# A feed-forward, retention and feed-forward block: routing by blocks, one stage per round, units without rows first, output products in turn over two column quarters

## The edit

Within the attention, routing goes by blocks of 512 tokens (half a quarter) instead of quarters. The functions `stats_block`, `rows_block`, `turn_block`, `choose_quarter` and `place_quarter` say in which round which stage of which block is done: statistics of block b in round 2b + 4, rows in 2b + 5, transposes and logits in 2b + 6. Seven blocks have their rows written within the attention (six before), six are turned and routed there as before; the placing of quarter 2 moves from behind the last round into it. In the second feed-forward layer the last quarter starts one unit earlier, and `unit_tables` one unit earlier.

The unit numbers in the constant table are reversed, so that units without rows come first. A table `wait_of` gives each unit the value of the semaphore `units_ready` that its load waits for: 2f + 1 (tables made) without rows, 2f + 2 (all scatters over, raised by GpSimd before it sends its first results) with rows. All loads still wait for the padding.

The output products of four heads go in the order 0, 2, 1, 3, so that neighbours lie in two different column quarters by turns.

The diff, cut to its core:

```diff
...
@@ -166,11 +170,15 @@
         self.t, self.f, self.s, self.r, self.rows = t, f, t["s"], t["r"], t["rows"]
         self.scattered = t["scattered"][f]
 
-    def stats(self, dve, chain, k):
-        row_stats(dve, chain, self.t["x"], self.r["m"], quarter_tiles(k))
-
-    def scale(self, pool, k):
-        row_scale(pool, self.t, self.r["m"], quarter_tiles(k), self.f * QUARTERS + k + 1)
+    def scaled(self, b):
+
+        return b // 2 + 1 if self.f == 0 else QUARTERS + b + 1
+
+    def stats(self, dve, chain, tiles):
+        row_stats(dve, chain, self.t["x"], self.r["m"], tiles)
+
+    def scale(self, pool, tiles):
+        row_scale(pool, self.t, self.r["m"], tiles, self.scaled(tiles.start // UT))
 
     def ids(self, pool, k):
 
...
@@ -354,7 +362,8 @@
         chain.then(dve.tensor_tensor(row_left[:, :], row_left[:, :], passed[:, :, EXPERTS - 1], ALU.mult))
         chain.then(dve.tensor_tensor(row_f[:, :], row_f[:, :], row_left[:, :], ALU.add))
         dve.tensor_copy(r["row_of"][:, :], row_f[:, :])
-        dve.tensor_copy(r["fill_row"][:, :], next_row[:, :]).then_inc(self.s["experts_done"], 1)
+        dve.tensor_scalar(r["wait_of"][:, :], passed[:, :, EXPERTS - 1], -1.0, 2.0 * self.f + 2.0, ALU.mult, ALU.add)
+        dve.tensor_copy(r["fill_row"][:, :], next_row[:, :]).then_inc(self.s["units_ready"], 1)
 
 
 def run_steps(eng, step):
@@ -391,8 +400,8 @@
         self.t, self.f, self.s, self.c, self.r = t, f, t["s"], t["c"], t["r"]
         self.routing = Routing(t, f)
         self.scattered, self.y_rows = t["scattered"][f], t["y_rows"][f]
-        self.late = ((2, 0), (3, 3)) if f == 0 else ((3, 1),)
-        self.tables_at = 5 if f == 0 else 3
+        self.late = ((2, 0), (3, 3)) if f == 0 else ((3, 0),)
+        self.tables_at = 5 if f == 0 else 2
 
     def need(self, eng, name, value):
         past(eng, self.s, self.f, name, value)
@@ -423,10 +432,12 @@
             need(sp, "tail_kept", u - 1)
             need(sp, "x_turned", u - 1)
             first = sp.value_load(r["row_of"][0:1, bass.ds(u, 1)], min_val=0, max_val=PAD_UNIT + UNIT)
+            ready = sp.value_load(r["wait_of"][0:1, bass.ds(u, 1)], min_val=1, max_val=4)
+            sp.wait_ge(s["units_ready"], ready)
             sp.dma_start(c["unit_rows"][p][:, :, :], scattered[bass.ds(first, UNIT), :]
                          .rearrange("(t p) c -> p t c", p=P)).then_inc(s[f"rows_loaded{p}"], 16)
 
-        need(sp, "experts_done", 1)
+        need(sp, "units_ready", 1)
         for u in range(2):
             load_w1(u, u)
             load_w2(u, u)
@@ -439,7 +450,6 @@
                          t["a"]["padding"][fill:fill + UNIT, :].rearrange("(p j) c -> p j c", p=P)
                          ).then_inc(s["filled"], 16)
 
-        need(sp, "scattered", 16 * TOP * TILES)
         need(sp, "filled", 16 * EXPERTS)
         sp.wait_ge(s["pads_filled"], 32)
         for u in range(2):
@@ -460,6 +470,9 @@
 
     def send_units(self, pool):
         t, s, c = self.t, self.s, self.c
+        self.need(pool, "scattered", 16 * TOP * TILES)
+        self.need(pool, "units_ready", 1)
+        pool.memset(t["ready"][:, :], 0.0).then_inc(s["units_ready"], 1)
         need, y_rows = self.need, self.y_rows
         number = t["number"]
 
@@ -668,7 +681,9 @@
             p = like % 2
             for quarter, first in self.late:
                 if like == first:
-                    routing.first_rows(dve, 2 * quarter)
+                    if self.f == 0:
+                        routing.first_rows(dve, 2 * quarter)
+                    need(dve, "rows_first", 2 * quarter + 1)
                     routing.first_rows(dve, 2 * quarter + 1)
             for k in range(CHUNKS):
                 if like < UNITS:
@@ -725,11 +740,31 @@
     return values[:, c, :, :, :].rearrange("p h j v -> p h (j v)").rearrange("p h (k v) -> p h k v", v=VD)[:, :, 0:4:3, :]
 
 
-HIDDEN = ((0, 6), (1, 10), (2, 14))
-
-
-def block_tiles(j):
-    return slice(j * UT, (j + 1) * UT)
+def event(like, first):
+
+    b = (like - first) // 2
+    return b if (like - first) % 2 == 0 and 0 <= b < BLOCKS - 1 else None
+
+
+def stats_block(like):
+    return event(like, 4)
+
+
+def rows_block(like):
+    return event(like, 5)
+
+
+def turn_block(like):
+    b = event(like, 6)
+    return b if b is not None and b < BLOCKS - 2 else None
+
+
+def choose_quarter(like):
+    return like // 4 - 2 if like in (8, 12, 16) else None
+
+
+def place_quarter(like):
+    return like // 4 - 2 if like in (9, 13, 17) else None
 
 
 def block_in(like):
...
@@ -909,14 +943,15 @@
                 pool.tensor_tensor(sum_terms[:, :], q_all[:, :], key_sums[:, :], ALU.mult
                                    ).then_inc(s["sum_terms_done"], 1)
             scatters(like, 1)
+            j = stats_block(like)
+            if j is not None:
+                routing.scale(pool, block_tiles(j))
+                if j % 2:
+                    routing.ids(pool, j // 2)
             if 1 <= like <= BATCH:
                 scale(0, 2 * b - 1)
             if block_in(like):
                 row_scale(pool, t, m, block_tiles(block_in(like)), block_in(like) + 1)
-            for quarter, first in HIDDEN:
-                if like == first:
-                    routing.scale(pool, quarter)
-                    routing.ids(pool, quarter)
 
         for b in range(BATCH + 2):
             step(b, b)
@@ -953,7 +988,7 @@
 
                 pe.matmul(out_bank[1][:, first // 8, :], state[:, first:first + 8, :].rearrange("p h v -> p (h v)"),
                           q_dec[q][:, :], start=True, stop=False, skip_group_check=True)
-            for h in range(first, first + 4):
+            for h in (first, first + 2, first + 1, first + 3):
                 quad, half = h // 2 % 4 * 32, h // 8
                 last = pe.matmul(out_bank[c][quad:quad + 32, half, :], values[q][:, c, h // 2, h % 2, :],
                                  probs[:, c, h, :], start=c == 0 and h % 2 == 0, stop=h % 2 == 1,
...
@@ -1016,13 +1050,12 @@
                 values_and_gates(0)
             if mid:
                 score_pair(0, 2, b, q)
-                for quarter, first in HIDDEN:
-                    if b in (first + 1, first + 2):
-                        pe.wait_ge(s["heads_kept"], (b - 1) * CH)
-                        routing.turn(pe, 2 * quarter + b - first - 1, route_bank)
-                    if b == first + 4:
-                        pe.wait_ge(s["heads_kept"], (b - 1) * CH)
-                        routing.place(pe, quarter, route_bank)
+                if turn_block(b) is not None:
+                    pe.wait_ge(s["heads_kept"], (b - 1) * CH)
+                    routing.turn(pe, turn_block(b), route_bank)
+                if place_quarter(b) is not None:
+                    pe.wait_ge(s["heads_kept"], (b - 1) * CH)
+                    routing.place(pe, place_quarter(b), route_bank)
             if new:
 
                 pe.wait_ge(s["parts_done"], 2 * b + 1)
...
@@ -1056,6 +1088,9 @@
                 pe.wait_ge(s["state_kept"], b)
                 pe.wait_ge(s["q_dec_done"], b)
                 outputs(1, 0, b, q)
+            if not mid and place_quarter(like) is not None:
+                pe.wait_ge(s["heads_kept"], (b - 1) * CH)
+                routing.place(pe, place_quarter(like), route_bank)
             if old:
                 pe.wait_ge(s["gated_done"], b - 1)
                 if mid:
@@ -1095,8 +1130,6 @@
 
         for b in range(BATCH + 2):
             step(b, b)
-        pe.wait_ge(s["heads_kept"], BATCH * CH)
-        routing.place(pe, HIDDEN[-1][0], route_bank)
 
     def scalar(act):
         def normalise_batch(b, p):
@@ -1148,18 +1181,20 @@
             if 2 <= like:
                 keep_heads(1, b - 1, p)
                 square(1, b - 1, p)
-            for quarter, first in HIDDEN:
-                if like == first + 1:
-                    routing.act_rows(act, 2 * quarter, 0, t["s"]["rows_first"])
+            if place_quarter(like) is not None:
+                routing.tanh(act, place_quarter(like))
+            if rows_block(like) is not None:
+                routing.act_rows(act, rows_block(like), 0, t["s"]["rows_first"])
+            if rows_block(like - 1) is not None:
+                routing.act_rows(act, rows_block(like - 1), 1, t["s"]["rows_second"])
             if like < BATCH:
 
                 act.wait_ge(s["q_all_done"], b + 1)
                 wait_past(act, s["scored"], (b - 1) * (CH * HEAD_GROUPS))
                 act.copy(q_hi[:, :], q_all[:, :]).then_inc(s["q_high"], 1)
                 spread_out(spread_hi[p], q_all)
-            for quarter, first in HIDDEN:
-                if like in (first + 1, first + 2):
-                    routing.keep_turned(act, 2 * quarter + like - first - 1, route_bank)
+            if turn_block(like) is not None:
+                routing.keep_turned(act, turn_block(like), route_bank)
             if like < BATCH:
```

(80 more changed lines are left out.)

2 lines of the change are left out of this document (1 added, 1 removed).

## The computation

```python
x = x + 0.5 * ffn(layernorm(x))       # shared expert + 2 of 8 experts by router
x = x + attn(layernorm(x))            # 16 heads, decay mask, group norm, silu gate
x = x + 0.5 * ffn(layernorm(x))       # the same weights

# ffn: D 128, hidden 512
logits  = xf @ router_w.T + router_b;  routing = softmax(logits)
sel_w, sel_idx = top_k(routing, 2);    sel_w = sel_w / sel_w.sum(-1)
out = shared(xf) + sum over the two chosen of sel_w * expert(xf)
expert(x) = gelu(x @ w1.T + b1) @ w2.T + b2

# attn: qk = (rotated q) (rotated k) * mask;  qk = qk / clip(|qk.sum(-1)|, 1)
# out = qk @ v;  normed per head of 16;  (silu(g) * out) @ Wo + bo
```

## Where the time went without the edit

| | kernel before |
|---|---|
| median of three runs | 915.08 us |
| profiled execution, time / span | 921.1 us / 919.3 us |
| TensorE busy | 750.2 us (82%) |
| VectorE busy | 710.6 us (77%) |
| ScalarE busy | 510.5 us (56%) |
| GpSimd busy | 525.1 us (57%) |
| mean granted clock of TensorE | 0.869 |
| first load of a routed unit's rows issued | 116.7 us |
| attention's output products | 318.2 to 647.4 us |

### Its profile

One profiled execution on the slowest core, in us unless ns is written; L12 is line 12 of the kernel. 1 busy time (PEld: TensorE's weight loads), 2 busy tenths in 40 slices (PEclk: granted clock), 3 DMA queues, 4 the chain that ended last, 5 costly groups with the idle time before them and its releaser, 6 DMA issues.

```text
span 919.3 us, 16699 instructions
## 1 busy us (share of the span) xinstructions
PE 750.2 (82%) x4344; PEld 570.9 (62%) x4344; DVE 710.6 (77%) x1881; ACT 510.5 (56%) x1102; POOL 525.1 (57%) x541
## 2 busy tenths in 40 slices
PE   3688479999990898988997899879498799999940
PEld 3577358888870556655665566556376688888830
DVE  5888759999982588896776688665588799999934
ACT  2555258988970444453552446333364488989840
POOL 1777705666675254765544777576584316767670
PEclk9998879999995589997795799687589899999975
DMA  8011635565634000000000000000012545655519
GB/s 299 32 53 50 188 86 158 163 169 156 166 89 147 18 24 23 3 1 1 1 2 0 16 13 16 7 18 19 15 43 77 157 112 156 168 160 166 154 46 280
DMA packets 67850, 79.40 MB, mean 86 GB/s; under 512 B 8881, under 2 KB 49969, under 8 KB 67377
## 3 DMA queue, kind: packets, MB, share of 16 engines
q1 hardware_dynamic: 57808, 58.11, 22.5%
q0 software_dynamic: 9984, 20.60, 6.6%
HBM read 56.00 MB, written 28.00 MB: 91 GB/s over the span
## 4 chain that ended last, share of the span: by engine, by line
PE 52%; POOL 14%; DVE 13%; issue 12%; DMA 4%; ACT 3%; SPq 1%; POOLq 0%; DVEq 0%; ACTq 0%
PE m_bank L63 9%; PE m_bank L65 9%; PE m_bank L64 9%; POOL scattered L316 7%; PE r_score L944 5%; PE r_out L958 4%; POOL r_o_rstd L866 3%; POOL y_rows L474 2%; PE m_bank L527 2%; PE m_bank L536 2%; DVE r_probs L1229 2%; DVE m_h_lo L688 1%; DMA y_rows<-m_y,number 1%; DMA last_y<-y_rows 1%; PE r_turn L1064 1%
## 5 line engine op out<-in xcount | busy, mean ns | idle before, releaser
L474 POOL DMA_INDIRECT y_rows<-m_y,number x184 | 191.3, 1040 | 62.6 <-issue 62.0
L688 DVE TENSOR_TENSOR m_h_lo<-m_h,m_h_hi 128x512 fp32r<-128x512 f32 x248 | 171.6, 692 | 3.4
L606 ACT ACTIVATE m_h<-m_bank,bias_of 128x512 f32<-128x512 f32 x184 | 128.6, 699 | 42.6 <-PE m_bank L65 39.6
L678 DVE CAST m_h_hi<-m_h 128x512 fp32r<-128x512 f32 x248 | 111.7, 451 | 26.0 <-ACT m_h L606 25.4
L1229 DVE TENSOR_TENSOR r_probs<-r_score,r_mask 128x512 f32<-128x512 f32 x128 | 87.7, 687 | 47.5 <-PE r_score L944 46.3
L866 POOL TENSOR_TENSOR r_o_rstd<-r_o_var,r_power 128x16 f32<-128x16 f32 x32 | 93.1, 2910 | 47.6 <-DVE r_o_var L1268 47.4
L316 POOL DMA_INDIRECT scattered<-late_rows,place x64 | 68.0, 1063 | 32.5 <-issue 18.8
L63 PE MATMUL m_bank<-m_x_hi,m_w_hi 128*128 128x512 f32 x184 | 80.9, 440 | 2.8 <-DVE m_x_lo L647 2.8
L958 PE MATMUL r_out<-r_probs,r_values 128*32 128x128 f32 x1024 | 81.3, 317 | 0.0
L316 POOL DMA_INDIRECT scattered<-rows,place x64 | 65.6, 1025 | 24.7 <-issue 16.2
L65 PE MATMUL m_bank<-m_x_hi,m_w_lo 128*128 128x512 f32 x184 | 73.2, 398 | 0.0
(11 more groups left out here) (225 smaller groups left out, 1879.2 us busy)
## 6 DMA issues: line engine op xcount, KB each, us to landing
m_unit_rows<-scattered SPq DMA_DIRECT2D x46, 260.0 KB
m_w_raw<-in_experts SPq DMA_DIRECT2D x46, 258.5 KB
m_w_raw<-in_experts SPq DMA_DIRECT2D x46, 256.0 KB, 2.7
scattered<-in_padding SPq DMA_DIRECT2D x16, 260.0 KB
y_in<-y_rows SPq DMA_DIRECT2D x16, 256.0 KB, 3.9
last_y<-y_rows SPq DMA_DIRECT2D x8, 512.0 KB, 7.4
y_rows<-m_y,number POOLq DMA_INDIRECT x184
x<-in_x SPq DMA_DIRECT2D x4, 512.0 KB, 5.6
```

The costliest lines, as they stand in the source:

```text
L474: pool.indirect_dma_start(y_rows, bass.IndirectOffsetOnAxis(ap=number[p][:, j:j + 1], axis=0), c["y"][p][:, j, :], None).then_inc(s[f"y_se ...
L606: act.activation(c["h"][:, k, :], up_bank[k][:, :], ACT.Gelu_apprx_tanh, bias=bias).then_inc(s["gelu_done"], 1)
L678: dve.tensor_copy(c["h_hi"][:, p, k, :], c["h"][:, k, :]).then_inc(s["h_high"], 1)
L688: dve.tensor_tensor(c["h_lo"][:, p, k, :], c["h"][:, k, :], c["h_hi"][:, p, k, :].bitcast(F32), ALU.subtract).then_inc(s["h_split"], 1)
```

## On the chip

Faster: a run takes 4.0% less time than it did.

The changed kernel takes 879.10 us (median of 4 runs, 875.05 to 883.46) against 914.87 us before: a ratio of 0.960 (95% interval 0.955 to 0.966), 35.8 us less. The two profiled executions have spans of 919.3 and 881.6 us, 37.7 us apart; they lie 6.2 and 4.4 us over the medians (921.1 and 883.5 us as device times), so a difference between two traces is a little off that of the medians.

A forecast was written before the change was run, and what follows sets the result against it. The prediction took TensorE to bound most stretches, with only the gaps in its work to win. Its terms, 9 + 4 + 8 + 4 = 25 us, took 915 to 890 us, 8 in 10 between 873 and 904.

The forecast's parts named there:

- the attention's waits: Attention rounds: most of TensorE's 11.8 us waiting for rows goes, as rows are written a round ahead; 9 us counted.
- the output products: Output products: alternating quarters let them overlap by a sixth, 13 us of TensorE time; 4 us counted.
- the end of the attention: End of attention: placement products and tables move under the wait for GpSimd's powers, and statistics halve; about 4 us.
- the routed units: Start of routed units: first loads move up by perhaps 5 us, the second gap of 3.5 us goes; 8 us counted.
- way to the slower side: Routing in nearly every round multiplies short waits; clock stays low over two more 20 us stretches: 927 us, slower 0.04.

## Afterwards

### Why the prediction was right, and where it was not

The forecast was 890 us with a range of 873 to 904; the kernel took 879.1 us, 35.8 us less than before. The direction and the range held. Of the four terms that made up the forecast's 25 us, the one for the attention's waits was far too small, the one for the output products came to nothing, the one for the end of the attention was about right, and of the one for the routed units the larger part came to nothing. That the sum held is in part luck: terms that did not come were made good by one that was worth more than three times what was counted.

**Main cause.** The attention gave 29.6 of the 37.7 us between the two profiled executions, and what gave it is when the routing's stages are done within the attention. In the kernel before, the routing's statistics (VectorE), the rows' powers (GpSimd, behind another power of 2.9 us), the normed rows (ScalarE) and their transposes (TensorE) followed each other with no slack over the end of a round, 8.4 us from the start of the statistics to ScalarE's inputs. TensorE waited 2.9, 4.2 and 4.7 us for it, and its clock was granted at half speed behind each wait, for 16 us behind the first and for some 4 and 3 us behind the others. The change puts a round between the stages, and it puts the rows' powers ahead of the other power. Two single edits of the kernel before show that this matters: with the transposes of two of the three quarters a round later it took 12.7 us less than its own runs of before by the median of all its ten runs, and 15.6 less without the three longest; with only GpSimd's two powers exchanged it took 903.4 us, 10.4 less. From the other side, the changed kernel with the stages tight again, eight tiles of statistics in a piece and the powers last took 897.5 us, 18.4 more than the change.

**The attention's waits: right in kind, mis-sized.** The forecast took 11.8 us of TensorE's waits for normed rows as all that the attention could give, and counted 9. The waits did go, all of them, but they are the smaller part of what came. Between the first and the last of the sixteen sums, one for each sequence, TensorE did nearly the same number of matmuls before and after (window; length, TensorE, weight loads, VectorE, ScalarE, GpSimd, granted clock, DMA share, GB/s; first before, then after):

```profile
349.50:660.00 310.50, 267.25 (x1974) 181.72 (x1973) 227.68 (x654) 132.98 (x335) 189.39 (x166) 0.82 0.03 10
```
```profile
349.60:630.50 280.90, 250.46 (x1981) 169.72 (x1979) 233.79 (x694) 134.68 (x339) 196.25 (x178) 0.89 0.04 11
```

TensorE's idle time fell from 43.3 to 30.4 us, 12.8 less, and its busy time by 16.8 us, at a granted clock of 0.89 against 0.82. So the step that failed is the size of the attention's term: the 16.8 us of busy time were not in it. The forecast used the clock only in its way to the slower side, not in the sum. In one round this is seen closely: in the kernel before with GpSimd's two powers exchanged, a round that lost a wait of 2.9 us became 6.3 us shorter.

Only two levels stand behind these means, 1.2 and 2.4 GHz: right behind the first wait of the kernel before four transposes take 1.09 us, and 0.66 us where the wait is gone. The lower level then stayed for 16.3 us:

```profile
426.50:442.80 16.30, 16.28 (x89) 11.27 (x91) 8.41 (x18) 5.32 (x14) 5.72 (x7) 0.50 0.00 1
```

The Trainium skill, TensorE: Matmul & The Clock Gate, Part 1, says that "the default state is throttled, and activity releases the throttle". The trace agrees in that the clock, full ahead of the wait, was at half behind it and came back while TensorE worked; how long that took differs widely, 16.3 us of work here and some 4 us behind the second wait.

That the clock alone makes up the difference between wait and gain is read from these windows, not shown by a run that holds one of them fixed. Nor are the waits for rows the only gaps with low clock behind them: the two longest stretches at half clock before, 24 and 21 us, stand behind other gaps of 1.8 to 2.8 us. With the powers exchanged the clock was low behind the same gaps for some 7 us each. Whether the rows' waits had a part in that, or one execution differs so from another, stays open.

**Not in the forecast at all: the order on GpSimd.** The forecast spoke of ScalarE's rows as if they were late because of the round they stood in. Put back into the round of the transposes alone, in the changed kernel, they cost nothing (879.7 us). What made them late was also what stood ahead of them: in the kernel before, the rows' power moved ahead of the heads' power on GpSimd brought TensorE's waits for rows from 11.8 down to 4.2 us and the time down by 10.4.

**The output products: wrong.** The forecast gave 4 us to products in two column quarters by turns, on the condition that they overlap by a sixth. Undone alone in the changed kernel, the order made 879.6 us against 879.1, and a group of eight records takes 0.63 us in the new order and 0.64 in the old. The Trainium skill, TensorEngine Tiling (Array Packing), Key Properties, says that different tiles can load weights and multiply in parallel; no run here shows a gain of the new order over the old, which already went through two column quarters in four heads.

**The end of the attention: right, slightly large.** 4 us were counted for moving quarter 2's placement away from there and for halved statistics; from the last sum to the last layer's first product the time fell from 6.4 to 3.0 us, 3.4 less. The placement is gone from there, and the statistics take 0.88 us for four tiles where they took 1.56 for eight, as the chain of waits after shows:

```profile
631.01 0.88 DVE m_stats L71 x4
```

**The routed units: 8 counted, about 5 came, the larger part of the count not at all.** The forecast was right that the padding, not the scatters, holds units without rows back, but still gave their first loads 5 us. They got none: the first loads in the first layer are issued at 117.1 us, at 116.7 before, and the wait for them is 15.6 us, 15.2 before. With the units in their old order the changed kernel takes 880.4 us and its last layer is no longer. The rest of the count was a second gap of 3.5 us, at the first routed unit of the last layer, which was to go as the tables come a step earlier. It went, and stayed away with the units in their old order. The 4.8 us of the last layer fit the tables and the last quarter's routing, which start a unit earlier; this is what is left, not a run.

**What stays open.** The changed kernel with tight stages and powers last needs 296.0 us from the first to the last sum, the full change 280.9, the kernel before 310.5. So 15.1 of the attention's 29.6 us are shown by what was put back; the other 14.5, which hold the second blocks of the quarters, the scatters' rounds and quarter 2's placement, were not taken apart. The trace of before, of an execution of 921.1 us where the median is 914.9, may also show more of them than a usual one would.

### What to carry to other kernels

When work is threaded into a pipelined loop, look at the whole row of engines that hand it on: a round of slack at either end was enough here, and the short link ahead of the long one on the engine in the middle brought a good part of it; no run here shows a cost of either. Price a wait of TensorE in such a loop by the length of the round with it and without it, since the lower clock behind it can cost as much again as the wait. And before work is put first because it needs less input, look for the input that it does need and when that one lands.

### What the runs showed of the hardware

Half clock outlasted the gap ahead of it by very different lengths. After a gap of 2.9 us TensorE was busy for 16.28 of 16.30 us at a granted clock of 0.50; behind a gap of 4.2 us the clock was full again some 4 us after work began. In the 26 us around the first gap, 141 matmuls were done with a granted clock of 0.67, against 181 at 0.87 where the gap was gone.

The clock of one and the same kernel differs from run to run, and the time with it: among thirteen runs of the kernel before, 913.4 us stand beside a mean granted clock of 0.885 and 925.3 us beside 0.860.

GpSimd's power over 16 columns takes 2.90 us, over 8 columns 1.65 us, over 4 columns 1.02 us: some 0.16 us a column and 0.4 us besides (worked out from the three), so one small piece in front of a large one delays it little, and a large one in front of a small one delays it much.
